# Running the two batches of each attention layer as one loop of sixteen head pairs, with the order of fills changed in the self layer

## What was changed

The layer is no longer two calls: both batches are projected first, and then one loop runs over 16 pairs, 8 of each batch, with one lead of first-pass tiles at its beginning. q and k of batch 1 are stacked while the loop runs, by DMAs that ScalarE issues at a fixed step (`LOAD_AT`) for heads 0 to 7 and at step 1 of batch 1 for heads 8 to 15. The mask rows of `qs` are cleared in halves. The output projection of batch 0 and its update of x are done inside the loop, at two steps of batch 1. Each batch has its own values in `vreg` where they come from x; small tiles move to make room. In the self layer alone, at steps with `qh == 0`, the first-pass tile is filled ahead of the transposed scores and not behind them.

```diff
+LOAD_AT = {"self": 66, "cross": 9, "win": 9, "top": 9}
...
+    def calls(name):
+        if ATT[name]["kind"] in ("cross", "top"):
+            out.append(("ckv", name))
+        out.extend([("proj", name, 0), ("turn", ln[name], 1), ("proj", name, 1)])
...
+        out.append(("attn", name))
...
+def both_steps(kind):
+    return [(b, i, *step) for b in range(B) for i, step in enumerate(steps_of(kind))]
...
-    tasks = [("p1", p, u) for p in range(HP) for u in range(units)]
+    tasks = [("p1", b, p, u) for b in range(B) for p in range(HP) for u in range(units)]
...
+def between(kind):
+    per = len(steps_of(kind)) // HP
+    first, second = (6, 10) if per > 2 else (0, 1)
+    pair = (HP + 1) if per > 2 else (HP + 3)
+    return {pair * per + first: 0, pair * per + second: 1}
...
 # TensorE, attn
-                steps = steps_of(kind)
-                for i, (p, qh, kt) in enumerate(steps):
-                    scores(i, p, qh, kt)
-                    side(ahead[i])
-                    if qh and i > 1:
-                        values(i - 3)
+                steps = both_steps(kind)
+                for n, (b, i, p, qh, kt) in enumerate(steps):
+                    if qh == 0 and kind == "self":
+                        side(ahead[n])
+                        scores(b, i, p, qh, kt)
+                    else:
+                        scores(b, i, p, qh, kt)
+                        side(ahead[n])
+                    if n in between(kind):
+                        post(a, 0, (between(kind)[n],), "first")
+                    if qh and n > 1:
+                        values(n - 3)
...
 # ScalarE, attn
+                    if i == LOAD_AT[kind] and b == 0:
+                        loads(a, 1, 0)
+                    if i == 1 and b == 1:
+                        loads(a, 1, 1)
...
 # VectorE, attn
+                for n, (b, i, p, qh, kt) in enumerate(steps):
+                    side(ahead[n])
+                    if n in between(kind):
+                        update(a, 0, between(kind)[n], ATT[a]["gate"], xn[:, 0:4, :])
...
 # GpSimd
+            def mask_rows(a, b, m):
...
-                pool.memset(v[ROWM:ROWM + 1, :], 0)
-                pool.memset(v[64 + ROWM:64 + ROWM + 1, :], 0).then_inc(sem("mzero"), mark("mzero", a, b))
-                pool.wait_ge(sem("mzero"), at("mzero", a, b))
+                v = qs[:, 4 * m:4 * m + 4, :].rearrange("p a b -> p (a b)").bitcast(U32)
+                pool.memset(v[ROWM:ROWM + 1, :], 0).then_inc(sem("mzero0"), mark("mzero0", a, b, m))
+                pool.wait_ge(sem("mzero0"), at("mzero0", a, b, m))
+                pool.memset(v[64 + ROWM:64 + ROWM + 1, :], 0).then_inc(sem("mzero"), mark("mzero", a, b, m))
+                pool.wait_ge(sem("mzero"), at("mzero", a, b, m))
```

More of the change, by code:

```diff
@@ L79, in schedule @@
 def schedule(stop):
[L84 to L88, removed]
+    names = ("x0", "s1", "x1", "m1", "w2", "t2", "m2", "moe")
+    if stop:
+        names = names[:names.index(stop) + 1]
     ln = {name: d["ln"] for name, d in (*ATT.items(), *MLP.items())}
     ln["moe"] = 7
[L91 to L109, removed]
+    out = [("prep",), ("norm", 0, 0), ("mods", 0), ("turn", 0, 0), ("norm", 0, 1)]
+    def calls(name):
+        if ATT[name]["kind"] in ("cross", "top"):
+            out.append(("ckv", name))
+        out.extend([("proj", name, 0), ("turn", ln[name], 1), ("proj", name, 1)])
+        if name == "x0" and len(names) > 1:
+            out.append(("mods", 1))
+        if name == "s1":
+            out.append(("mods", 2))
+        out.append(("attn", name))
@@ new lines, in schedule @@
+    calls("x0")
+    for name, nxt in zip(names, (*names[1:], None)):
+        n = ln.get(nxt)
+        if name in ATT:
+            if nxt:
+                out.append(("norm", n, 0))
+                if name != "t2":
+                    out.append(("turn", n, 0))
+            out.append(("post", name, 1))
+            if nxt:
+                if name == "t2":
+                    out.append(("turn", n, 0))
+                out.append(("norm", n, 1))
+        elif name in MLP:
+            for b in range(B):
+                out.append(("up", name, b))
+                if b == 0:
+                    out.append(("turn", ln[name], 1))
+                elif nxt:
+                    out.append(("turn", n, 0))
+                out.append(("down", name, b))
+                if nxt:
+                    out.append(("norm", n, b))
+        if nxt in ATT:
+            calls(nxt)
+        if nxt == "moe":
+            out.extend([("prep3", "keys"), ("turn", 7, 1)] + [("scores3", b) for b in range(B)] + [("prep3", "values")]
+                       + [("evidence", b) for b in range(B)] + [("router", b) for b in range(B)])
+            parts = [(b_, r) for b_ in range(B) for r in range(2)]
@@ L118, in body @@
                     out.append((stage, b_, r))
[L119 to L155, removed]
     return out
@@ L188, in side_plan @@
         order = [(start, j) for j in range(lead)] + [(row, 0) for row in ahead]
-        for p in range(HP):
-            after = (p + 1) * units - 1 + (2 if kind == "self" else 1)
+        for n in range(B * HP):
+            after = (n + 1) * units - 1 + (2 if kind == "self" else 1)
             row, _ = order[min(after, len(order) - 1)]
             j = row.index(tasks[after]) + 1 if after < len(tasks) else len(row)
-            row.insert(j, ("t", p))
+            row.insert(j, ("t", *divmod(n, HP)))
     return start, ahead
+def between(kind):
[3 more added lines that the diff above has]
+    return {pair * per + first: 0, pair * per + second: 1}
 def build(nc, ins, out, marks, stop=None):
@@ L274, in build, with vs_at, vs_head @@
         US = 8 * S
-        vsf = vs[:].rearrange("p a b c -> p (a b c)")
+        vsf = vreg[:]
+        def vs_at(a, b, t):
+            lo = (VBUF if ATT[a]["kind"] in ("self", "win") and b == 1 else 0) + t * H * (D + 1)
+            return vsf[:, lo:lo + H * (D + 1)].rearrange("p (h d) -> p h d", h=H)
+        def vs_head(a, b, t, h):
+            lo = (VBUF if ATT[a]["kind"] in ("self", "win") and b == 1 else 0) + (t * H + h) * (D + 1)
+            return vsf[:, lo:lo + 32]
         top_p = [vsf[:, 1024 + i * US:1024 + (i + 1) * US] for i in range(4)]
@@ L302, in build @@
                     split_no[(s[1], t, s[2], m)] = len(split_no)
-        relaxed = [s for s, following in zip(sched, sched[1:]) if s[0] == "norm" and following[0] == "attn" and following[1] != "t2"]
+        relaxed = [s for s, before in zip(sched[1:], sched) if s[0] == "norm" and before[0] == "attn" and before[1] != "t2"]
         def xn_sem(i, b):
@@ L310, in build @@
         ln_calls = [("ln", *s[1:]) for s in sched if s[0] == "turn"]
-        calls = [(s[1], s[2]) for s in sched if s[0] == "attn"]
+        calls = [(s[1], b) for s in sched if s[0] == "attn" for b in range(B)]
         step_no, group_no = {}, {}
@@ L377, in calls_before_mlp, with landed @@
             return {"m1": ("x1", B - 1), "m2": ("t2", B - 1)}.get(m)
+        def landed(t, b, m):
+            return f"{t}in{m}" + ("_act" if m == 0 and b == 1 else "")
         def stack_in(eng, t, a, b, m, n):
@@ L686, in side, with scores @@
                         if t[0] == "t":
-                            turn(t[1])
+                            turn(*t[1:])
                         else:
-                            first_pass(t[1], t[2])
-                def scores(i, p, qh, kt):
+                            first_pass(*t[1:])
+                def scores(b, i, p, qh, kt):
                     if kind == "top":
@@ L713, in scores, with values @@
                         mm.then_inc(sem(f"full{k}"), 1)
-                def values(i):
-                    p, _, kt = steps[i]
+                def values(n):
+                    b, i, p, _, kt = steps[n]
                     if kt == 0:
@@ L734, in values @@
                             if kind == "win":
[L735 removed]
+                                mm = pe.matmul(o[32 * c:32 * c + 32, t4 * P:(t4 + 1) * P], vs_head(a, b, 4 * qh + t4, 2 * p + j),
                                                e[qh][:, j, t4 * P:(t4 + 1) * P], start=True, stop=True, tile_position=(0, 32 * c))
@@ L738, in values @@
                                 vt = kt if kind == "self" else b
-                                mm = pe.matmul(o[32 * c:32 * c + 32, :], vs[0:nk, vt, 2 * p + j, :], e[qh][0:nk, j, :], start=(kt == 0),
+                                mm = pe.matmul(o[32 * c:32 * c + 32, :], vs_head(a, b, vt, 2 * p + j)[0:nk, :], e[qh][0:nk, j, :], start=(kt == 0),
                                                stop=(kind != "self" or kt == TB - 1), tile_position=(0, 32 * c))
@@ L744, in attn, with post @@
                 side(start)
-                steps = steps_of(kind)
-                for i, (p, qh, kt) in enumerate(steps):
-                    scores(i, p, qh, kt)
-                    side(ahead[i])
-                    if qh and i > 1:
```

(105 more changed lines are left out.)

99 lines of the change are left out of this document (53 added, 46 removed).

## What the kernel has to compute

```python
def attention(x, keys_from, Wq, Wk, Wv, Wo, gate):      # per batch
    h = layernorm(x)                                    # some with scale and shift
    q, k, v = h @ Wq, keys_from(h) @ Wk, keys_from(h) @ Wv
    p = softmax(q @ k.T / 4)                            # 1024x1024 (s1), 1024x77 (x0, x1, t2), 8 windows 128x128 (w2)
    return x + gate * ((p @ v) @ Wo)                    # gate is 1 in x0 and x1
```

## Baseline

| what | value |
|---|---|
| median of 3 runs | 1864.94 us (1858.21 to 1873.96) |
| the profiled execution's own time, and its span | 1863.68 us, span 1861.9 us |
| TensorE matmul busy | 1382.9 us (74%) |
| VectorE busy | 1248.3 us (67%) |
| ScalarE busy | 701.7 us (38%) |
| GpSimd busy | 526.3 us (28%) |
| mean granted TensorE clock | 0.81 |
| maxima of the self layer (L1332), 256 of them | 301.0 us busy, 30.3 us idle before them |
| exponentials and copies of all layers (L1045), 704 of them | 365.5 us busy, 354.8 us idle before them |

### One profiled run, no edit

How to read it: one execution, slowest core, us unless ns; L and a number is a source line. 1 busy time by engine, 2 the same in 40 slices (tenths; PEclk the granted TensorE clock), 3 DMA queues, 4 the chain that set the end, 5 groups by cost and what they waited for, 6 DMA issues and landing times. The chain is left out here.

```text
span 1861.9 us, 25932 instructions
## 1 busy us (share of the span) xinstructions
PE 1382.9 (74%) x9073; PEld 715.4 (38%) x9073; DVE 1248.3 (67%) x3124; ACT 701.7 (38%) x1204; POOL 526.3 (28%) x388
## 2 busy tenths in 40 slices
PE   2687868887678887778886765355347898999997
PEld 2432611112311114325564443233224456655565
DVE  8566388993789946675537476996997965434443
ACT  0243125776057773335423231332332221334431
POOL 6344125001030003432306533763762700000000
PEclk9765768999789997658995757557568999899998
DMA  5413501000600003221034523003003200000000
GB/s 174 117 53 61 133 15 54 7 7 9 113 4 7 7 6 81 64 51 34 1 76 82 138 40 77 1 10 71 1 9 111 80 1 12 2 1 12 12 12 12
DMA packets 57858, 81.75 MB, mean 44 GB/s; under 512 B 18557, under 2 KB 29058, under 8 KB 57474
## 3 DMA queue, kind: packets, MB, share of 16 engines
q1 hardware_dynamic: 43906, 55.09, 11.7%
q10 hardware_dynamic: 10272, 13.47, 4.4%
q0 software_dynamic: 3552, 11.54, 2.1%
HBM read 52.05 MB, written 17.25 MB: 37 GB/s over the span
## 5 line engine op out<-in xcount | busy, mean ns | idle before, releaser
L1045 ACT ACTIVATE area<-psum 128x512 f32<-128x512 f32 (+1 forms) x704 | 365.5, 599 | 354.8 <-PE psum L711 298.3
L1332 DVE TENSOR_REDUCE mhalves<-psum 128x2 f16<-128x1024 f32 x256 | 301.0, 1223 | 30.3 <-PE psum L661 29.5
L739 PE MATMUL psum<-area,vs 128*32 128x512 f32 (+1 forms) x1408 | 229.5, 730 | 90.8 <-DVE area L1399 90.5
L711 PE MATMUL psum<-qs,ks 49*128 49x512 f16 (+1 forms) x640 | 200.3, 449 | 57.5 <-ACT area L1045 41.5
L1668 POOL TENSOR_SCALAR vare<-mv 128x8 f32<-128x8 f32 x16 | 4.0, 248 | 593.0 <-DVE mv L1285 529.4
L711 PEld LDWEIGHTS psum<-qs,ks 49*128 49x128 f16 (+1 forms) x640 | 49.4, 103 | 294.1 <-issue 135.4
L661 PE MATMUL psum<-ks,qs 49*128 49x512 f16 x512 | 126.1, 427 | 35.4 <-DVE mhalves L1332 33.8
L526 PE MATMUL psum<-ht,wm 128*128 128x512 f16 x576 | 131.2, 390 | 14.1 <-ACT area L1073 8.2
L1704 POOL MEMSET qs<- 1x4096 uint32 x10 | 35.0, 3504 | 330.2 <-PE psum L711 313.5
L1334 DVE TENSOR_REDUCE m<-psum 128x8 f16<-128x616 f32 (+1 forms) x96 | 88.3, 937 | 47.6 <-PE psum L669 46.9
L526 PE MATMUL psum<-wm,area 128*128 128x256 f16 (+1 forms) x904 | 113.4, 287 | 7.5 <-DVE area L1572 2.4
(11 more groups left out here) (207 smaller groups left out, 2441.0 us busy)
## 6 DMA issues: line engine op xcount, KB each, us to landing
scratch<-area SPq DMA_DIRECT2D x28, 512.0 KB, 5.5
ht<-onorm SPq DMA_DIRECT2D x288, 32.0 KB, 2.0
qs<-scratch SPq DMA_DIRECT2D x60, 128.0 KB, 4.2
qs<-scratch ACTq DMA_DIRECT2D x60, 128.0 KB, 4.7
ks<-scratch SPq DMA_DIRECT2D x24, 128.0 KB, 4.1
ks<-scratch ACTq DMA_DIRECT2D x24, 128.0 KB, 7.6
stage<-in_L_xcond_w_m_dram POOLq DMA_DIRECT2D x12, 256.0 KB, 3.3
stage<-in_L_xcond_e_w_dram POOLq DMA_DIRECT2D x12, 256.0 KB, 3.1
```

The lines of the kernel that those rows point to most:

```text
L711: mm = pe.matmul(sl[k][0:nk, :], ks[lo:lo + HALF, 2 * p + j, at_:at_ + nk], qs[lo:lo + HALF, p, qh * 512:(qh + 1) * 512], start=True, stop ...
L739: mm = pe.matmul(o[32 * c:32 * c + 32, :], vs[0:nk, vt, 2 * p + j, :], e[qh][0:nk, j, :], start=(kt == 0), stop=(kind != "self" or kt == T ...
L1045: act.activation(to, src[0:nk, 0:512], ACT.Exp, scale=SCALE).then_inc(free(("s", a, b, i, j)), 1)
L1332: dve.tensor_reduce(mhalves[:, p % 2, n, :, t:t + 1], src, AX.X, ALU.max, negate=True).then_inc(free(("p1", a, b, p, u)), 1)
```

## Forecast, written ahead of the run

It took TensorE, ScalarE and VectorE together to bound the loops, and latency the stretch between batches; 30 (self) - 5 (tail tiles) + 15 (short layers) + 12 (t2) - 5 (order) = 47 us saved: 1818 us, range 1782 to 1850.

## On the chip

The kernel now needs 2.4% more time.

The changed kernel takes 1909.8 us (median of 4 runs, 1905.97 to 1913.12) where the kernel before takes 1864.6: the ratio is 1.0238, with a 95% interval of 1.019 to 1.0285. It is 45 us slower, and the forecast was 47 us faster. The profiled execution's span is 1908.6 us against 1861.9, and the mean granted clock is the same (0.811 against 0.81).

The account below looks back on a forecast made before the run.

Parts of the forecast that it names:

- bill of costs: All five layers: two stalls of 5 to 7 us per short layer, 5 us for the fill order, moved work at busy time.
- gross saving: Joining the batches in all five layers: the 47 us forecast before the charges for loads and order, 82 to 94 us.
- 20 less were forecast: Self layer: about 30 us fall away, less 5 us for first-pass tiles in old tail steps and 5 for the order.
- 15 less were: x0, x1 and w2: after the charged load stalls, about 5 us saved a layer, 15 us together.
- 12 less were: t2: VectorE is the bound and idles 13 of 31 us around the border; loads have time, so 12 us saved.
- Some 33 us are turning, projection and output projection that only move.: Self layer, between batches: of 63 us and the lead, some 33 us of work only move; about 30 us fall away.
- With several in a row I charge two stalls of 5 to 7 us for each layer.: x0, x1 and w2: batch 1's loads, issued one step before use, stall twice a layer, leaving about 5 us saved each.
- The new order of fills I count as a small loss.: Self layer: the first-pass tile ahead of the scores lengthens that round by about 0.2 us; 5 us lost over the layer.
- shorter waits of VectorE: Self layer: VectorE's waits get shorter with the new fill order, so the loss was taken as 5 us over the layer.
- The strongest way to the other side: Short layers stall 15 us at each of two late loads, 90 us in all: about 1875 us; slower by over 1%: 0.06.

## Looking back

### Why the prediction was wrong

**The main cause.** Joining the batches saves time, but the change pays for it at three places inside the joined loops, and what stood between the batches comes back outside them. The five borders between the batches (148.4 us) went, and 143.4 us came back, most of it ahead of the loops. The loops, which have five leads and tails fewer, grew from 950.1 to 1001.9 us. With three things taken out of the changed kernel together (the loads of batch 1 in the loop, the output projection of batch 0 in the loop, and the new order of fills) they take 886.2 us, so these cost 115.7 us in the loops, against 63.9 that the joining is worth there. One by one the three cost 52.0, 47.2 and 25.8 us of the kernel's time. Loads and projection are work that the kernel before does too; what is new is that they stand in the loop.

The step that failed is the prediction's bill of costs. It set 30 to 42 us for stalls at the loads, 5 us for the order, and for the projection, as for all work that moves, nothing beyond its busy time. Its gross saving was too high as well: with the charges for loads and order added back its 47 us are 82 to 94. The kernel with the three things taken out is 78 us under the one before, and does none of the projection of batch 0, some 7 us of matmuls in each of five layers (35 us, an estimate from the 7.17 us that it takes behind the loop of the self layer). By layer, from the end of one loop to the end of the next, the self layer became 16.0 us longer where 20 less were forecast, the three short layers (with the MLP that stands ahead of w2) 23.3 longer where 15 less were, the top-16 layer (t2) 1.0 longer where 12 less were; 6.4 us more stand behind the last loop, where nothing was put down; their cause stays open.

**"Some 33 us are turning, projection and output projection that only move."** They moved, but into a worse place. The prediction took the moved work as plain busy time. Before, a layer's batch 1 was normalised inside the loop of batch 0, and at the border the output projection of batch 0 ran while the loads of batch 1 were on their way, so that TensorE waited only 2.58 us for them. VectorE and TensorE in the second cross layer (x1) before the change (the row of 7.07 us is the projection):

```profile
729.39 2.70 DVE L1280 BATCH_NORM_STATS2 stats<-x 128x6 f32<-128x256 f32 x8
...
777.49 6.76 PE L526 MATMUL psum<-ht,wa 128*128 128x512 f16 x24 [3.62 <-issue]
784.09 7.07 PE L526 MATMUL psum<-wa,ht 128*128 128x256 f32 x32
793.74 0.47 PE L669 MATMUL psum<-ks,qs 49*128 49x77 f16 x15 [2.58 <-DMA qs<-scratch]
```

Batch 0's loop ran from 723.4 to 769.5 us, with the normalisation of batch 1 at 729.4. Now both batches must be turned and projected before the joined loop starts, and batch 1 must be updated and normalised first, which nothing hides any more. The changed kernel ahead of its x1 loop shows this chain (the first row is the output projection of s1's batch 1; VectorE's rows are the statistics and the normalisation of that batch for x1):

```profile
725.23 8.76 PE L541 MATMUL psum<-wa,ht 128*128 128x256 f32 x32 [4.33 <-issue]
736.55 2.71 DVE L1314 BATCH_NORM_STATS2 stats<-x 128x6 f32<-128x256 f32 x8
742.21 2.67 DVE L1326 TENSOR_SCALAR xn<-x,mv,cols 128x256 f32<-128x256 f32 x8 [2.28 <-POOL cols L1710]
745.23 4.60 PE L541 MATMUL psum<-ht,wa 128*128 128x512 f16 x12 [5.87 <-DVE area L1291]
...
758.03 7.61 PE L541 MATMUL psum<-ht,wa 128*128 128x512 f16 x24 [6.45 <-issue]
765.79 0.32 PE L685 MATMUL psum<-ks,qs 49*128 49x77 f16 x8 [0.15 <-DVE area L1291]
```

From the last value matmul (719.0) to the first of the next loop (765.8) lie 46.8 us, with three waits of TensorE of 4.3 to 6.5 us between the links of the chain (for two of them, marked "issue", the profile names no releaser). Before the change this stretch took 23.5 us, and the border inside x1 another 24.2: together the same, although the projection of x1's batch 0 has left it. In t2, where the prediction counted 12 us, the loop with the stretch ahead of it takes 291.7 us against 290.7.

**"With several in a row I charge two stalls of 5 to 7 us for each layer."** For the cross layers the mechanism was right: a load issued one step before its use stalls the loop, and TensorE's first pass waits 3.76 us for the data at the first of the two load steps in x0. The pairs at the loads grew by 9 us in x0, 10 in x1 and 24 in w2, the window layer, 43 us where three layers were charged 30 to 42 (the prediction's last paragraph says 25 to 35 for the same charges). In w2, which has twice as many loads, part of it is another stall, which the prediction did not have: ScalarE, busy with issuing, is late with its exponentials by 7.62 us. The self layer, s1, has this stall too, and there the prediction charged nothing, since the data comes in time. There ScalarE issues 12 DMAs of 0.45 us between exponentials at each of two places, and the pairs there grow by 12 us. With the order of fills put back and those issues given to SyncE, the kernel took 1870.3 us, 13.7 less than with the order alone put back. The Trainium skill, page "DMA: Bandwidth & Descriptors", section "Issuing engines are not separate DMA queues", says that issuing from several engines saves only the sequencer's time, usually small beside the DMA itself; the trace agrees that this time is what was saved (twelve issues are 5.4 us, at two places, and 13.7 us were saved), and shows that it is not small where the issuing engine sits in the loop: a load into `qs` takes 4.6 us to land, and issuing twelve takes longer.

**"The new order of fills I count as a small loss."** The sign and the reason were right, and the size was off. The round of TensorE that holds the moved tile grew by the 0.2 us that was forecast, from 2.67 to 2.88 us. Over the self layer's 128 rounds (8 in each of 16 pairs) 0.2 us make 26 us; the prediction came down to 5 by counting on shorter waits of VectorE, for which it gave no row. They did not come: with the order put back VectorE stands idle 40.2 us before its maxima, and with the new order 56.7. The steady pair went from 22.80 to 23.92 us, nine such pairs make 9.9 us, and putting the order back gave 25.8 us in all. The rest lies in the lead and at the output projection of batch 0, where the clock also stood lower for longer; in one long pair there, 6.5 us, it is not shown that the order is the cause.

**The output projection.** The prediction counted it among the TensorE work that only moves (some 7 us a layer by its two halves of 3.7 us). In the loop it is more: the pairs at and behind it grew by 12 us in x0 and x1, 15 in w2, 5 in t2 and 22 in s1. In s1 about half of this is not the projection: with it left out the two pairs still took 31.5 and 28.9 us, where the normalisation for the next layer follows it; with both moved behind the loop they took the steady 22.80. Windows of the changed kernel around it in s1 (columns: the window, its length, TensorE, weight loads, VectorE, ScalarE and GpSimd busy, then the granted clock, DMA share and GB/s):

```profile
545.00:560.00 15.00, 12.95 (x75) 6.36 (x74) 9.67 (x11) 5.32 (x10) 0.00 (x0) 1.00 0.00 1
560.00:580.00 20.00, 14.97 (x59) 2.38 (x63) 13.88 (x28) 7.85 (x16) 14.43 (x11) 0.57 0.00 1
580.00:596.00 16.00, 13.25 (x61) 2.06 (x53) 11.96 (x11) 7.15 (x15) 1.79 (x1) 0.68 0.04 10
596.00:615.00 19.00, 15.21 (x104) 3.31 (x108) 16.86 (x20) 13.23 (x27) 0.00 (x0) 1.00 0.03 8
```

And VectorE and TensorE at it:

```profile
544.09 3.69 PE L541 MATMUL psum<-wa,ht 128*128 128x256 f32 x16 [0.48 <-DMA ht<-onorm]
...
547.82 1.23 DVE L1483 TENSOR_TENSOR xn<-psum,gates 128x1024 f32<-128x1024 f32 x1 [2.75 <-PE psum L541]
...
553.76 3.72 PE L541 MATMUL psum<-wa,ht 128*128 128x256 f32 x16 [0.34 <-DVE mhalves L1368]
...
557.52 1.22 DVE L1483 TENSOR_TENSOR xn<-psum,gates 128x1024 f32<-128x1024 f32 x1 [2.38 <-PE psum L541]
```

Each half holds TensorE for 3.7 us in a stream that runs in program order, and no score or first-pass tile passes it; VectorE idles 2.4 to 2.8 us, then updates x while the first pass waits. ScalarE is busy 5.32 of 15 us. Yet the place is only a small part of it. Moved behind the loop together with the normalisation that follows it, on the kernel with the order put back, the work gave just 7.7 us, which is not clear of the noise: the loops lost 56.7 us and the stretches outside them gained 50.2. What the old schedule had, and neither place has, is a stretch where this work ran beside another batch's loads; that this is the whole reason was not shown, since no run put it back alone.

**The strongest way to the other side** was that the three short layers stall 15 us at each of six late loads, 90 us in all. The six stalls measured 43 us. The time came out slower because of the other costs beside them.

What stays open is how far each wait ahead of the loops could be hidden by another order of normalisation and projection; no run changed that alone.

### What to carry to other kernels

Joining two loops removes one tail and one lead, but work that filled the gap between them has to go somewhere: price it where it lands, with its waits, and not by its busy time. Before moving an instruction in an in-order stream, look at which stretch it hides in: the first-pass tile filled while TensorE waited anyway was free, and ahead of that wait it cost 0.21 of its 0.38 us in each round. Where there is a choice, issue transfers from an engine that has nothing to do in the loop.

### What the runs showed that was not expected

Twelve DMA issues kept ScalarE from its exponentials for 4.70 us, though the data was not needed for long after. And after the output projection in s1 the granted clock fell to a mean of 0.57 over 20 us and then 0.68 over 16 us, so mostly to the lower of its two levels, 1.2 GHz, with the value matmuls of a round at 1.93 us in place of 1.07. It fell at the end of a wait of TensorE for VectorE of 1.95 us, and another of 2.16 us followed 2 us later:

```profile
561.29 0.26 PE L697 MATMUL psum<-identh,m 128*16 128x128 f16 x1 [1.95 <-DVE mhalves L1368]
...
565.61 0.61 PE L677 MATMUL psum<-ks,qs 49*128 49x512 f16 x2 [2.16 <-DVE mhalves L1368]
```

With the order put back the clock was 0.77 over 545 to 560 us and back at 1.00 from 560, with no second long pair. But that kernel is the exception: the pair behind the projection was long in the trace of every other kernel that normalises there (27.3 to 29.3 us), also in the two that leave the projection out. Why it was short in the one is open.
